# Taking the key products apart around the key sum, and moving small work on ScalarE, GpSimd and VectorE, in an eight-core attention and mixture-of-experts kernel

## The chip, the cores and the metric

The kernel runs on the eight cores of one Trainium2 chip. Every core handles one image of the batch and none of them talks to another. The metric is device time in microseconds (us) of the slowest core. Each core has TensorE (PE, matmuls; its weight loads are shown apart as PEld), VectorE (DVE), ScalarE (ACT), GpSimd (POOL) and SyncE (SP), which issues the transfers. Every engine runs its own list of instructions in order and waits on semaphores.

## What is computed

The reference, cut to what matters:

```
def attention(x):                       # per image: 256 channels, 1024 positions, 8 heads of 32
    Q = elu(wq @ x + bq) + 1;  K = elu(wk @ x + bk) + 1;  V = (wv @ x + bv) / L
    KV = einsum('bhld,bhlv->bhdv', K, V)
    Z = 1 / (einsum('bhld,bhd->bhl', Q, K.sum(positions)) + 1e-6)
    return wo @ (einsum('bhld,bhdv,bhl->bhlv', Q, KV, Z) * L) + bo

x = x + attention(layernorm_over_channels(x))
t = tokens(x);  n = layernorm(t)        # 1024 tokens of 256 channels per image
gates = softmax(n @ W_gate + b_gate)    # 8 experts
w = relu(gates - 0.25 * sigmoid(n @ W_thr + b_thr));  w = w / sum(w)
out = t + sum_e w[:, e] * (n @ W_exp[e] + b_exp[e])
```

## The kernel before

**Tiling.** A core's 1024 tokens are eight tiles of 128 (t = 0 to 7) in four pairs (p = 0 to 3). A prologue of some 34 us makes keys and queries for all pairs; a steady part of eight steps then runs attention output, gate and experts tile by tile.

**Keys.** For each pair PE projects keys into a PSUM bank, VectorE scales them and adds the bias (L684), ScalarE takes the exponential (L499) and VectorE forms the feature map `k_o` (L689). `add_keys(p)` (L993) accumulates the products of the normalised input `n1` with `k_o` over all eight tiles in two accumulators, the halves c = 1 in bank 5 and c = 0 in bank 6. ScalarE copies each half out to `xk` (`products_out`, L513). `sum_keys` (L999) takes the key sum from half 1 alone. `form_kv` (L1006) needs both halves; VectorE masks its result to the heads (`mask_kv`, L740, the value mask), and `form_mix` (L1015) multiplies it with the output weights `wo_c`, which ScalarE makes in two steps (L461, L467). `mix_out` (L518) copies the result.

**Queries.** PE projects them (`project_queries`), VectorE scales (L696), ScalarE takes the exponential (L503), VectorE maps (L701). The denominator needs the product with the key sum: `dot_queries`, on VectorE for pair 0 (L708) and on GpSimd for the others (L354, which reads `k_sum`, copied out by ScalarE at L508). VectorE reduces the product (`denominator_sums`, L722), inverts it (L726, L729), and the queries are scaled (`scale_queries`, L733 on VectorE for pair 0, L360 on GpSimd for others), turned by PE (`turn_queries`, L1030) and copied (`queries_out`, L524). `denominator_sums(0)` writes into bank 6 and so waits until both halves of `xk` are copied; `denominator_sums(1)` waits for GpSimd's `dot_queries(1)`.

**Attention output and experts.** `attend(t)` gives the attention output; VectorE adds the residual `x_res` (`residual`, L750; `x_res` is made by GpSimd, `add_bias`, L341), PE turns the tokens (`turn_tokens`, L1057), ScalarE and VectorE split them in a high and a low part of type fp32r (L539, L766), and `gate` and `experts` multiply high and low parts with the split expert weights. The weights come in eight pieces: ScalarE makes the high part of piece n (`experts_high(n)`, L481, counted by `we_hi_set`), then GpSimd (L347) or VectorE (L652, the pieces in `DVE_PIECES`) the low part (`experts_low(n)`), which waits until `we_hi_set` is n + 1. VectorE makes the gate weights and adds the experts into `acc` (L813); the weights of a tile, stacked in `w_stack` (96 columns), are turned by PE (L1112, in the last tile L1115), copied to `w_turn` and multiplied with the expert biases (L1124).

**Order.** All engine programs are written out by hand as lists of such steps. Each engine executes its list strictly in that order. The low part of any piece must be made before PE reaches its columns: pieces 0 and 1 before `gate(0)`, 2 and 3 before `experts(0, 0)`, 4 and 5 before `experts(0, 1)`, the last two before `experts(0, 2)`. `wo` is loaded behind the first two groups of expert weights.

Of the kernel before, what the change touches and what calls it, by code (L numbers as in the profile page):

```python
# [42 lines left out]
DVE_PIECES = (0, 2)  # L43
# [23 lines left out]
def build(nc, x_cm, x_tm, wk, wq, wv, wv_last, wo, b_rows, b_wide, w_gated, b_exp, out):  # L67
    ctx = ExitStack()
    with ctx:
        def sb(name, shape, dt=F32):  # L70
            return ctx.enter_context(nc.sbuf_tensor(name, shape, dt))
# [7 lines left out]
        def f32(ap):  # L79
            return ap.bitcast(F32)  # L80

        ident = sb("ident", [P, P])
        ones = sb("ones", [P, P])
# [122 lines left out]
        varied_set, n1_gp = sem("varied_set"), sem("n1_gp")  # L206
# [40 lines left out]
        def _(sp):  # L247
# [28 lines left out]
            sp.dma_start(wv_rep[:, :], wv_last).then_inc(ld_wv_last, 16)  # L276
            load_experts(0)
            load_experts(1)
            sp.dma_start(wo_raw[:, :, :], wo).then_inc(ld_wo, 16)
# [10 lines left out]
        def _(gp):  # L290
# [22 lines left out]
            gp.wait_ge(const_set, ROW_CONSTS)  # L313

# [117 lines left out]
            add_bias(1)  # L432
            value_weights()
            experts_low(1)
# [5 lines left out]
            experts_low(7)  # L440
            scale_tokens(0)
            scale_queries(1)
            scale_tokens(1)
            dot_queries(2)
# [4 lines left out]
        def _(act):  # L449
# [60 lines left out]
            def products_out():  # L510
                for n, c in enumerate((1, 0)):
                    act.wait_ge(keys_added, n + 1)
                    act.activation(xk[:, c * C:(c + 1) * C], xk_banks[c][:, 0:C], ACT.Copy).then_inc(xk_set, 1)  # L513
# [84 lines left out]
            projection_biases()  # L598
            normalise(0)
            keys_exp(0)  # L600
# [3 lines left out]
            normalise(2)  # L604
            keys_exp(2)
            keys_exp(3)
            queries_exp(0)
            experts_high(0)
            experts_high(1)
            experts_high(2)  # L610
            experts_high(3)
            queries_exp(1)
            experts_high(4)
            output_weight_means()
            products_out()
            output_weights()
            key_sums_out()
            experts_high(5)
            mix_out()
            experts_high(6)  # L620
            queries_out(0)
# [12 lines left out]
        def _(dve):  # L634
# [293 lines left out]
        def _(pe):  # L928
# [54 lines left out]
            def add_keys(p):  # L983
# [7 lines left out]
                for c in (1, 0):  # L991
# [114 lines left out]
            def turn_weights_out(t):  # L1106
                pe.wait_ge(w_stack_step, 3 * t + 3)
                if t == 0:
                    pe.wait_ge(q_set, PAIRS)
                if t < TILES - 1:  # L1110
# [144 lines left out]
```

## Time and profile before

| | |
|---|---|
| median of 3 runs | 92.89 us (92.7 to 92.92) |
| profiled execution | 93.76 us |
| its span, first to last instruction, slowest core (core 1) | 91.9 us |
| spans of the eight cores | 89.9 to 91.9 us |
| granted TensorE clock of the cores | 0.994 to 1.000 |
| PE busy in core 1 | 86.8 us (94%) |
| VectorE busy | 69.8 us (76%) |
| GpSimd busy | 62.0 us (67%) |
| ScalarE busy | 44.2 us (48%) |

The profiled execution took 93.76 us, of which 91.9 us are the span of its slowest core and 1.86 us lie around it. It is 0.87 us above the median of the runs. All times of single instructions are counted from the start of that span. "Busy" of PE counts matmuls whose ends are modelled, so the distance from one start to the next says more than the duration of one.

### The profile page before, as it was taken

How to read it: one execution, taken by the hardware profiler on the slowest of the kernel's cores; microseconds unless marked ns; L12 is line 12 of the kernel's file. 1: busy time of each engine (PE TensorE's matmuls, PEld its weight loads, DVE VectorE, ACT ScalarE, POOL GpSimd, SP SyncE). 2: the span in 40 equal slices, each digit the busy share in tenths (PEclk: the TensorE clock that was granted, in tenths of full speed). 3: DMA queues.
4: the chain of work that ended last, by engine and by line, in shares of the span. 5: the costliest groups of instructions: out<-in, count | busy, mean ns of one | idle time of the engine just before them, and what ended most of it. 6: DMA issues, size and time to landing. Idle time of an engine off the chain costs nothing.

```text
span 91.9 us, 1713 instructions; the slowest of 8 cores (89.9 to 91.9 us)
## 1 busy us (share of the span) xinstructions
PE 86.8 (94%) x472; PEld 75.0 (82%) x472; DVE 69.8 (76%) x229; ACT 44.2 (48%) x131; POOL 62.0 (67%) x125
## 2 busy tenths in 40 slices
PE   6996999999999999999999999999999999999940
PEld 6983888888788888898888898898899899888840
DVE  1116788999859699899797997895885975989860
ACT  4100746779976767541545355246266156353100
POOL 6600638999999999530689998689838549458600
PEclk9999999999999999999999999999999999999997
DMA  1769999896000000000000101002001001001021
GB/s 31 218 149 307 292 305 312 252 325 254 10 7 0 0 0 0 0 4 0 7 0 0 57 0 56 4 0 64 0 0 57 0 0 57 0 0 57 7 61 57
DMA packets 4379, 6.78 MB, mean 74 GB/s; under 512 B 433, under 2 KB 1809, under 8 KB 4370
## 3 DMA queue, kind: packets, MB, share of 16 engines
q1 hardware_dynamic: 4368, 6.67, 23.4%
q8 instruction: 4, 0.07, 0.3%
q14 instruction: 5, 0.04, 0.2%
q10 hardware_dynamic: 2, 0.00, 0.0%
HBM read 5.62 MB, written 1.05 MB: 73 GB/s over the span
## 4 chain that ended last, share of the span: by engine, by line
PE 72%; DVE 8%; DMA 7%; ACT 5%; issue 2%; SPq 1%; DVEq 0%
PE bank L931 63%; DMA x_in<-in_x_cm 7%; ACT we_hi L481 3%; DVE bank L684 2%; DVE acc_last L865 2%; PE bank L1030 2%; PE bank L1057 2%; ACT q_e L503 1%; PE bank L1124 1%; PE bank L1006 1%; PE bank L1015 1%; ACT wo_c L461 1%; DVE bank L696 1%; PE bank L1112 1%; PE bank L999 1%
## 5 line engine op out<-in xcount | busy, mean ns | idle before, releaser
L931 PE MATMUL bank<-we_hi,n_hi 128*128 128x512 f32 (+2 forms) x82 | 22.8, 359 | 0.0
L931 PE MATMUL bank<-we_hi,n_lo 128*128 128x512 f32 (+2 forms) x82 | 21.8, 347 | 0.0
L931 PE MATMUL bank<-we_lo,n_hi 128*128 128x512 f32 (+2 forms) x82 | 21.6, 345 | 0.0
L931 PEld LDWEIGHTS bank<-we_lo,n_hi 128*128 128x128 f32 x82 | 14.2, 188 | 2.1
L931 PEld LDWEIGHTS bank<-we_hi,n_lo 128*128 128x128 f32 x82 | 14.1, 188 | 2.1
L813 DVE SCALAR_TENSOR_TENSOR acc<-bank,w_scale,acc 128x256 f32<-128x256 f32 x28 | 13.5, 481 | 0.8 <-PE bank L931 0.4
L931 PEld LDWEIGHTS bank<-we_hi,n_hi 128*128 128x128 f32 x82 | 13.2, 189 | 1.0
L534 ACT ACTIVATE square<-x 128x256 f32<-128x256 f32 x8 | 3.4, 419 | 12.0 <-DVE x L750 12.0
L347 POOL TENSOR_TENSOR we_lo<-we_raw,we_hi 128x512 fp32r<-128x512 f32 (+1 forms) x6 | 8.9, 1510 | 0.1
L397 POOL TENSOR_TENSOR triple<-bias_sum,x_in 128x256 f32<-128x256 f32 x7 | 5.2, 737 | 5.3 <-ACT x_in L572 5.2
L539 ACT ACTIVATE n_hi<-bank 128x256 fp32r<-128x256 f32 x8 | 3.1, 386 | 9.7 <-PE bank L1057 9.7
L931 PE MATMUL bank<-q_w,x_in 128*128 128x256 f32 x32 | 7.7, 379 | 0.0
L993 PE MATMUL bank<-k_o,n 128*128 128x256 f32 x32 | 7.2, 379 | 0.0
L993 PEld LDWEIGHTS bank<-k_o,n 128*128 128x128 f32 x32 | 6.1, 190 | 0.8
L931 PEld LDWEIGHTS bank<-q_w,x_in 128*128 128x128 f32 x32 | 5.9, 190 | 0.7
L931 PEld LDWEIGHTS bank<-k_w,x_in 128*128 128x128 f32 x24 | 4.5, 190 | 2.1 <-issue 1.5
L931 PE MATMUL bank<-k_w,x_in 128*128 128x256 f32 x24 | 5.4, 382 | 0.7 <-DMA x_in<-in_x_cm 0.7
L385 POOL TENSOR_TENSOR pair_sum<-x_in 128x256 f32<-128x256 f32 x7 | 5.1, 735 | 1.2 <-ACT x_in L555 1.2
L402 POOL TENSOR_TENSOR y<-acc,triple 128x256 f32<-128x256 f32 x7 | 5.2, 736 | 1.0
L317 POOL TENSOR_SCALAR var<-stats 128x2 f32<-128x2 f32 x4 | 0.8, 211 | 7.2 <-DVE stats L661 7.0
L391 POOL TENSOR_TENSOR bias_sum<-pair_sum,x_in 128x256 f32<-128x256 f32 x7 | 5.2, 738 | 0.0
L341 POOL TENSOR_TENSOR x_res<-x_tok,b_og 128x512 f32<-128x512 f32 x4 | 5.1, 1285 | 0.0
(138 smaller groups left out, 193.2 us busy)
## 6 DMA issues: line engine op xcount, KB each, us to landing
we_raw<-in_w_gated SPq DMA_DIRECT2D x3, 512.0 KB, 11.4
x_in<-in_x_cm SPq DMA_DIRECT2D x4, 256.0 KB, 6.9
x_tok<-in_x_tm SPq DMA_DIRECT2D x4, 256.0 KB, 8.3
out_x<-y SPq DMA_DIRECT2D x8, 128.0 KB, 2.0
we_raw<-in_w_gated SPq DMA_DIRECT2D x1, 522.0 KB, 9.9
wkq_t<-in_wk SPq DMA_DIRECT2D x1, 256.0 KB, 2.7
wkq_t<-in_wq SPq DMA_DIRECT2D x1, 256.0 KB, 8.3
wv_t<-in_wv SPq DMA_DIRECT2D x1, 256.0 KB, 8.5
```

What stands on the lines that cost most here:

```text
L341: gp.tensor_tensor(x_res[:, pair(p)], x_tok[:, pair(p)], b_o.unsqueeze(1).to_broadcast([P, 2, C]), ALU.add).then_inc(x_res_set, 1)
L347: gp.tensor_tensor(we_lo[:, k, cols], we_raw[:, k, cols], f32(we_hi[:, k, cols]), ALU.subtract).then_inc(we_lo_gp, 1)
L385: gp.tensor_tensor(pair_sum[:, :], scaled[:, t % 2, 0], scaled[:, t % 2, 1], ALU.add).then_inc(pair_set, 1)
L391: gp.tensor_tensor(bias_sum[:, :], pair_sum[:, :], scaled7[:, t % 2], ALU.add).then_inc(bias_sum_set, 1)
L397: gp.tensor_tensor(triple[:, :], bias_sum[:, :], b_term[:, t % 2], ALU.add).then_inc(triple_set, 1)
L402: gp.tensor_tensor(y[:, t], acc[:, t % 2], triple[:, :], ALU.add).then_inc(y_set, 1)
L481: act.activation(we_hi[:, k, padded(GROUPS[g])], we_raw[:, k, padded(GROUPS[g])], ACT.Copy).then_inc(we_hi_set, 1)
L534: act.activation(square[:, :], x2[:, i], ACT.Square, accum_out=power[:, i:i + 1]).then_inc(power_set, 1)
L539: act.activation(flat(n2_hi[:, t % 2]), p_tn[:, 0:C], ACT.Copy).then_inc(n2_hi_set, 1)
L813: dve.scalar_tensor_tensor(acc[:, i], psum, w_scale[:, i, e:e + 1], acc[:, i] if base is None else base, ALU.mult, ALU.add).then_inc(acc_s ...
L931: m = pe.matmul(to, a, b, start=first and n == 0, stop=last and n == len(terms) - 1)
L993: last = pe.matmul(xk_banks[c][:, 0:C], n1[:, t, half(c)], k_o[:, t], start=t == 0, stop=t == TILES - 1)
```

## The change

On PE, half 1 of pairs 2 and 3 is accumulated first, then half 0 of pair 2, then the key sum, then half 0 of pair 3. Both tiles of `project_queries(2)` now stand between `form_kv` and `form_mix`. On ScalarE, `products_out` is two separate steps; the copy of half 1, the second query exponential and the output weights stand ahead of the copy of half 0, and most high pieces stand behind the copy of the key sum. On VectorE `mask_kv` and the low piece 2 are moved behind `scale_queries(0)`, and piece 0 goes to GpSimd, where `add_bias(1)` moves from ahead of the pieces to behind them. `wo` is loaded before the expert weights. The turn of the gate weights becomes an ordinary fp32r matmul with a copy of the identity in that type, made once by GpSimd.

```diff
-DVE_PIECES = (0, 2)
+DVE_PIECES = (2,)
...
             sp.dma_start(wv_rep[:, :], wv_last).then_inc(ld_wv_last, 16)
+            sp.dma_start(wo_raw[:, :, :], wo).then_inc(ld_wo, 16)
             load_experts(0)
             load_experts(1)
-            sp.dma_start(wo_raw[:, :, :], wo).then_inc(ld_wo, 16)
...
             gp.wait_ge(const_set, ROW_CONSTS)
+            gp.tensor_copy(ident_r[:, :], ident[:, :]).then_inc(ident_r_set, 1)
...
-            add_bias(1)
             value_weights()
+            experts_low(0)
             experts_low(1)
...
-            experts_low(7)
             scale_tokens(0)
             scale_queries(1)
+            experts_low(7)
             scale_tokens(1)
+            add_bias(1)
             dot_queries(2)
...
-            def products_out():
-                for n, c in enumerate((1, 0)):
-                    act.wait_ge(keys_added, n + 1)
-                    act.activation(xk[:, c * C:(c + 1) * C], xk_banks[c][:, 0:C], ACT.Copy).then_inc(xk_set, 1)
+            def products_out(c):
+                act.wait_ge(keys_added, 2 - c)
+                act.activation(xk[:, c * C:(c + 1) * C], xk_banks[c][:, 0:C], ACT.Copy).then_inc(xk_set, 1)
...
+            keys_exp(0)
             normalise(0)
-            keys_exp(0)
...
             normalise(2)
+            output_weight_means()
             keys_exp(2)
...
+            queries_in(1)
             queries_map(0)
-            queries_in(1)
-            experts_low(0)
             queries_map(1)
-            experts_low(2)
             dot_queries(0)
-            mask_kv()
             denominator_sums(0)
             invert_denominators(0)
             scale_queries(0)
+            mask_kv()
+            experts_low(2)
             denominator_sums(1)
...
-                    pe.transpose(p_be[0:STACK, 0:P], f32(w_stack[:, t % 2]), ident[:, :]).then_inc(w_turned, 1)
+                    pe.matmul(p_be[0:STACK, 0:P], w_stack[:, t % 2], ident_r[:, :], start=True, stop=True).then_inc(w_turned, 1)
...
-            add_keys(2)
-            add_keys(3)
+            add_keys(2, (1,))
+            add_keys(3, (1,))
+            add_keys(2, (0,))
             sum_keys()
+            add_keys(3, (0,))
             form_kv()
-            project_queries(2, 1)
+            project_queries(2)
             form_mix()
-            project_queries(2, 1, 1)
             turn_queries(0)
```

ScalarE before, from the first query exponential to the high piece behind the key sum; bank 5 and bank 6 are halves 1 and 0, bank 4 holds the key sum, and each `we_hi` row is a piece or two:

```order
L503 ACTIVATE q_e<-bank0,neg_one 128x512
L481 ACTIVATE we_hi<-we_raw 128x522 x2
L481 ACTIVATE we_hi<-we_raw 128x512 x2
L503 ACTIVATE q_e<-bank1,neg_one 128x512
L481 ACTIVATE we_hi<-we_raw 128x512
L461 ACTIVATE wo_c<-wo_raw 128x256 x2
L513 ACTIVATE xk<-bank5 128x256
L513 ACTIVATE xk<-bank6 128x256
L467 ACTIVATE wo_c<-wo_raw,wo_c 128x256 x2
L508 ACTIVATE k_sum<-bank4 128x256
L481 ACTIVATE we_hi<-we_raw 128x512
```

ScalarE in the changed kernel, from the first half of the output weights on:

```order
L464 ACTIVATE wo_c<-wo_raw 128x256 x2
L502 ACTIVATE k_e<-bank2,neg_one 128x512
L502 ACTIVATE k_e<-bank3,neg_one 128x512
L484 ACTIVATE we_hi<-we_raw 128x522
L506 ACTIVATE q_e<-bank0,neg_one 128x512
L484 ACTIVATE we_hi<-we_raw 128x522
L515 ACTIVATE xk<-bank5 128x256
L506 ACTIVATE q_e<-bank1,neg_one 128x512
L470 ACTIVATE wo_c<-wo_raw,wo_c 128x256 x2
L515 ACTIVATE xk<-bank6 128x256
L511 ACTIVATE k_sum<-bank4 128x256
L484 ACTIVATE we_hi<-we_raw 128x512 x3
```

Before, pieces 0 to 4 stand ahead of the copies of `xk` and of the key sum; now only pieces 0 and 1 do, and pieces 2, 3 and 4 stand behind the copy of the key sum.

GpSimd before, from the last normalised pair on (`we_lo` rows are low pieces 1, then 3 and 4, then 5 to 7):

```order
L328 TENSOR_SCALAR n1<-x_tok,rstd1,shift1 128x255 x2
L341 TENSOR_TENSOR x_res<-x_tok,b_og 128x512
L334 TENSOR_TENSOR wv_t<-wv_t,wv_rep 128x256
L335 TENSOR_TENSOR wv_t<-wv_t,wv_rep 127x256
L347 TENSOR_TENSOR we_lo<-we_raw,we_hi 128x522
L347 TENSOR_TENSOR we_lo<-we_raw,we_hi 128x512 x2
L354 TENSOR_TENSOR q_dot<-q_o,k_sum 128x512
L347 TENSOR_TENSOR we_lo<-we_raw,we_hi 128x512 x3
L368 TENSOR_SCALAR var2<-power 128x1
```

GpSimd in the changed kernel, the same stretch (pieces 0 and 1, 3 and 4, 5 and 6, then 7):

```order
L330 TENSOR_SCALAR n1<-x_tok,rstd1,shift1 128x255 x2
L336 TENSOR_TENSOR wv_t<-wv_t,wv_rep 128x256
L337 TENSOR_TENSOR wv_t<-wv_t,wv_rep 127x256
L349 TENSOR_TENSOR we_lo<-we_raw,we_hi 128x522 x2
L349 TENSOR_TENSOR we_lo<-we_raw,we_hi 128x512 x2
L356 TENSOR_TENSOR q_dot<-q_o,k_sum 128x512
L349 TENSOR_TENSOR we_lo<-we_raw,we_hi 128x512 x2
L370 TENSOR_SCALAR var2<-power 128x1
```

A 522-column piece has taken the place of the `x_res` step ahead of `dot_queries(1)`, and one piece less stands directly behind it.

VectorE before, from the second low piece to the first residual:

```order
L652 TENSOR_TENSOR we_lo<-we_raw,we_hi 128x512
L708 TENSOR_TENSOR q_dot<-q_o,bank4 128x512
L740 TENSOR_TENSOR kv<-bank7,mask 128x256
L722 TENSOR_REDUCE bank6<-q_dot 128x16
L726 TENSOR_SCALAR den_e<-bank6 128x16
L729 RECIPROCAL z<-den_e 128x16
L733 TENSOR_TENSOR qz<-q_o,z 128x512
L722 TENSOR_REDUCE bank6<-q_dot 128x16
L696 SCALAR_TENSOR_TENSOR bank2<-bank2,rstd1,b_kq1 128x256 x2
L726 TENSOR_SCALAR den_e<-bank6 128x16
L729 RECIPROCAL z<-den_e 128x16
L750 SCALAR_TENSOR_TENSOR x2<-bank4,mean1,x_res 128x256
```

VectorE in the changed kernel, the same stretch:

```order
L711 TENSOR_TENSOR q_dot<-q_o,bank4 128x512
L725 TENSOR_REDUCE bank6<-q_dot 128x16
L729 TENSOR_SCALAR den_e<-bank6 128x16
L732 RECIPROCAL z<-den_e 128x16
L736 TENSOR_TENSOR qz<-q_o,z 128x512
L743 TENSOR_TENSOR kv<-bank7,mask 128x256
L655 TENSOR_TENSOR we_lo<-we_raw,we_hi 128x512
L725 TENSOR_REDUCE bank6<-q_dot 128x16
L699 SCALAR_TENSOR_TENSOR bank2<-bank2,rstd1,b_kq1 128x256 x2
L729 TENSOR_SCALAR den_e<-bank6 128x16
L732 RECIPROCAL z<-den_e 128x16
L753 SCALAR_TENSOR_TENSOR x2<-bank4,mean1,x_res 128x256
```

The mask and the low piece now stand between the scaled queries of pair 0 and the second denominator sum, which itself still stands ahead of the first residual.

## Rows read from the trace of the kernel before

**Rows 1.** The page: busy time by engine, and the chain's shares.

```profile
PE 86.8 (94%) x472; PEld 75.0 (82%) x472; DVE 69.8 (76%) x229; ACT 44.2 (48%) x131; POOL 62.0 (67%) x125
...
PE 72%; DVE 8%; DMA 7%; ACT 5%; issue 2%; SPq 1%; DVEq 0%
```

**Rows 2.** Timeline of PE, prologue: start us, us, line, operation, count [idle before].

```profile
16.40 3.62 PE L931 MATMUL bank<-q_w,x_in 128*128 128x256 f32 x16
19.85 5.34 PE L993 MATMUL bank<-k_o,n 128*128 128x256 f32 x24
25.41 0.70 PE L999 MATMUL bank<-xk,last_row 128*128 128x256 f32 x2 [0.21 <-ACT xk L513]
...
32.64 0.38 PE L1057 MATMUL bank<-ident,x 128*128 128x128 f32 x2
```

**Rows 3.** Timeline of ScalarE, 18 to 28 us.

```profile
18.84 1.47 ACT L499 ACTIVATE k_e<-bank,neg_one 128x512 f32<-128x512 f32 x2 [0.72 <-DVE bank L684]
...
20.99 2.20 ACT L481 ACTIVATE we_hi<-we_raw 128x522 fp32r<-128x522 f32 x4
23.09 0.68 ACT L503 ACTIVATE q_e<-bank,neg_one 128x512 f32<-128x512 f32 x1
...
24.98 0.65 ACT L513 ACTIVATE xk<-bank 128x256 f32<-128x256 f32 x2
...
26.93 0.39 ACT L508 ACTIVATE k_sum<-bank 128x256 f32<-128x256 f32 x1 [0.51 <-DVE q_dot L708]
```

**Rows 4.** Timeline of GpSimd, single low pieces and the query product.

```profile
22.91 1.80 POOL L347 TENSOR_TENSOR we_lo<-we_raw,we_hi 128x522 fp32r<-128x522 f32 x1
...
27.59 1.26 POOL L354 TENSOR_TENSOR q_dot<-q_o,k_sum 128x512 f32<-128x512 f32 x1
...
28.82 1.72 POOL L347 TENSOR_TENSOR we_lo<-we_raw,we_hi 128x512 fp32r<-128x512 f32 x1
...
31.87 1.28 POOL L347 TENSOR_TENSOR we_lo<-we_raw,we_hi 128x512 fp32r<-128x512 f32 x1
```

**Rows 5.** Timeline of VectorE, 26 to 33 us.

```profile
26.21 0.69 DVE L708 TENSOR_TENSOR q_dot<-q_o,bank 128x512 f32<-128x512 f32 x1 [0.95 <-PE bank L999]
...
28.59 0.82 DVE L733 TENSOR_TENSOR qz<-q_o,z 128x512 f32<-128x512 f32 x1
29.33 0.68 DVE L722 TENSOR_REDUCE bank<-q_dot 128x16 f32<-128x512 f32 x1
29.92 0.87 DVE L696 SCALAR_TENSOR_TENSOR bank<-bank,rstd,b_kq 128x256 f32<-128x256 f32 x2
...
30.90 0.25 DVE L729 RECIPROCAL z<-den_e 128x16 f32<-128x16 f32 x1
31.98 0.48 DVE L750 SCALAR_TENSOR_TENSOR x<-bank,mean,x_res 128x256 f32<-128x256 f32 x1 [0.83 <-PE bank L931]
```

**Rows 6.** Timeline of all engines in step 1, where PE waits for VectorE.

```profile
47.29 0.99 DVE L813 SCALAR_TENSOR_TENSOR acc<-bank,w_scale,acc 128x256 f32<-128x256 f32 x2
...
47.81 0.51 PE L931 MATMUL bank<-we_hi,n_hi 128*128 128x256 f32 x2
```

**Rows 7.** Timeline of PE around a turn of gate weights, step 3.

```profile
62.48 0.40 PE L931 MATMUL bank<-we_hi,n_lo 128*128 128x256 f32 x2
62.72 0.27 PE L1112 MATMUL bank<-ident,w_stack 128*96 128x128 f32 x1
...
63.30 0.63 PE L931 MATMUL bank<-we_lo,n_hi 128*128 128x512 f32 x2
63.76 0.62 PE L931 MATMUL bank<-we_hi,n_lo 128*128 128x512 f32 x2
```

**Rows 8.** Transfers: kind, count, KB each, us from issue to landing.

```profile
we_raw<-in_w_gated SPq DMA_DIRECT2D x1, 522.0 KB, 9.9
...
wo_raw<-in_wo SPq DMA_DIRECT2D x1, 256.0 KB, 11.0
```

**Rows 9.** Busy time by stretch: stretch, us, PE, PEld, DVE, ACT, POOL, clock, DMA.

```profile
86.00:91.90 5.90, 2.44 (x20) 2.20 (x18) 2.81 (x6) 0.00 (x0) 0.77 (x2) 0.91 0.15 46
```

More of the change, by code:

```diff
@@ L82, in build @@
         ident = sb("ident", [P, P])
+        ident_r = sb("ident_r", [P, P], F32R)
         ones = sb("ones", [P, P])
@@ L205, in build @@
         const_set, ones_set, pad_set = sem("const_set"), sem("ones_set"), sem("pad_set")
-        varied_set, n1_gp = sem("varied_set"), sem("n1_gp")
+        varied_set, n1_gp, ident_r_set = sem("varied_set"), sem("n1_gp"), sem("ident_r_set")
         w_pair_set, w_mean_done, w_set_in = sem("w_pair_set"), sem("w_mean_done"), sem("w_set_in")
@@ L604, in _ @@
             normalise(2)
+            output_weight_means()
             keys_exp(2)
             keys_exp(3)
+            experts_high(0)
             queries_exp(0)
-            experts_high(0)
             experts_high(1)
+            products_out(1)
+            queries_exp(1)
+            output_weights()
+            products_out(0)
+            key_sums_out()
             experts_high(2)
             experts_high(3)
-            queries_exp(1)
             experts_high(4)
[L614 to L617, printed above, removed]
+            mix_out()
             experts_high(5)
-            mix_out()
+            queries_out(0)
             experts_high(6)
-            queries_out(0)
             mix_high()
@@ L981, in project_queries, with add_keys @@
                     project(t, 1, q_banks[p], q_projected)
-            def add_keys(p):
+            def add_keys(p, columns=(1, 0)):
                 if p == 0:
@@ L990, in add_keys @@
                 pe.wait_ge(k_set, p + 1)
-                for c in (1, 0):
+                for c in columns:
                     for t in (2 * p, 2 * p + 1):
@@ L1109, in turn_weights_out @@
                     pe.wait_ge(q_set, PAIRS)
+                    pe.wait_ge(ident_r_set, 1)
                 if t < TILES - 1:
                     need(pe, b_term_set, t)
-                    pe.transpose(p_be[0:STACK, 0:P], f32(w_stack[:, t % 2]), ident[:, :]).then_inc(w_turned, 1)
+                    pe.matmul(p_be[0:STACK, 0:P], w_stack[:, t % 2], ident_r[:, :], start=True, stop=True).then_inc(w_turned, 1)
                 else:
                     pe.wait_ge(q_turn_lo_set, PAIRS - 1)
-                    pe.transpose(p_tq[0:STACK, 0:P], f32(w_stack[:, t % 2]), ident[:, :]).then_inc(w_turned, 1)
+                    pe.matmul(p_tq[0:STACK, 0:P], w_stack[:, t % 2], ident_r[:, :], start=True, stop=True).then_inc(w_turned, 1)
             def expert_biases(t):
```

## The prediction

> **What bounds the kernel now.** I read the page first. PE is busy 94% of the span and carries 72% of the chain that ended last [rows 1], so a microsecond counts only if it moves PE, or moves an engine that PE then waits for. Next I read PE's timeline in the prologue. The 24 passes of the key products start at 19.85 us; a pass of 256 columns takes 0.2155 us (the 16 query passes from 16.40 to 19.85), so PE is free at 25.02 us, and the key sum starts at 25.41, waiting for `xk` [rows 2]. That is the one clear gap there, 0.39 us, and its reason stands on ScalarE: both halves of `xk` are copied from 24.98 on [rows 3]. Third, I followed what `turn_tokens(0)` at 32.64 needs: the residual, which VectorE starts at 31.98, 0.83 us after it was free [rows 5]. So VectorE has 0.83 us of slack there and no more. Last, I looked at where PE waits later. In step 1 the expert matmul at 47.81 starts when the addition that began at 47.29 has ended (0.48 us for one of the two) [rows 6]. VectorE works almost without a pause from the first residual to there, so what delays that residual comes through to PE whole.
>
> **Key halves and key sum.** The PE work is the same, in another order: 8 passes for pair 1 end at 19.85 + 1.72 = 21.57, the eight of half 1 at 23.30, half 0 of pair 2 at 24.16. The copy of half 1 can start at 23.5 (some 0.2 after the last pass's slot) and is done at 23.9, before PE needs it. The key sum takes 24.16 to 24.59 instead of 25.41 to 25.9. Half 0 of pair 3 ends at 25.45, its copy runs 25.68 to 26.06. The gap of 0.39 us is gone, and the product on VectorE no longer starts at 26.21 [rows 5] but at about 25.1. This gain is real, but it has to survive the rest.
>
> **ScalarE.** The first half of the output weights (two copies, 0.8 us) goes into the pause of 0.72 us that ends at 18.84, in which ScalarE waited for VectorE [rows 3]. It needs `wo` at 18.0. The first expert group is issued at 8.81 and lands 9.9 us later, at 18.7; `wo` landed 11.0 us after 10.14, at 21.1 [rows 8]. One place of 256 KB in the queue is about 1.1 us (from the group ahead of it to `wo`), so `wo` now lands near 17.6 and the first group near 19.8, ahead of its use at 20.3. Cost nil; if `wo` came 1 us late, 0.6 us would be lost on the third key exponential.
>
> What follows is the heart of the matter. ScalarE now does pieces 0 and 1 and the first query exponential until 22.0, then waits for half 1 until 23.5. Behind that wait stands the second query exponential: 23.8 to 24.5 instead of 23.09 to 23.77 [rows 3]. VectorE maps at 24.5 and starts the product at 25.1, done 25.8. ScalarE copies half 0 at 25.68 and the key sum at 25.95, and only then comes to pieces 2 and 3, at 0.53 us each (four in 2.10 [rows 3]) from 26.23: piece 3 is ready at 27.4. Before it was ready at 23.1.
>
> **GpSimd.** Its list is strict: pieces 0, 1, 3, 4, then `dot_queries(1)`. Pieces 0 and 1 run 21.7 to about 24.7; without `x_res` ahead (1.27 us) they start early. Then it waits 2.7 us for piece 3. A low piece takes 1.28 us alone (31.87), and 1.72 us at 28.82, where VectorE's scaled queries of 28.59, both operands in SBUF, run beside it; the longest takes 1.80 [rows 4, 5]. Now piece 3 starts beside the scaled queries (27.3 to 28.1), piece 4 meets VectorE's moved piece 2; I take 1.72 for both, with 1.28 and 1.80 as bounds. GpSimd: 27.4 + 2 × 1.72 = 30.85, the product 1.26 more [rows 4], 32.1 (31.2 to 32.3 by the bounds). It was 28.85.
>
> The Trainium skill, "SBUF — State Buffer", section "Who interferes with whom", says that a VectorE instruction with two SBUF inputs and a GpSimd instruction that reads SBUF lock each other out whole, whoever comes first. By that rule VectorE's piece 2 would queue behind piece 3 and piece 4 behind piece 2, some 0.3 us more than my sum. The trace agrees as far as it goes, since 1.72 is about 1.28 plus the 0.59 us that VectorE still had to run.
>
> **VectorE.** `mask_kv` (0.34) and piece 2 (0.7) behind the scaled queries end by 29.2 to 30. `denominator_sums(1)`, which started at 29.33 [rows 5], now waits for GpSimd until 32.15. Everything behind it is held: the sum 0.59 us, the scaling of pair 2 0.79, the inversion 0.44 (starts 29.33, 29.92, 30.71 and the reciprocal's end 31.15 [rows 5]), then the residual at 32.15 + 1.85 = 34.0. It was 31.98: 2.0 us later, after using up the 0.83.
>
> **PE in between.** `form_kv` ends near 26.6, both tiles of queries at 28.3, `form_mix` waits for the mask (28.5), `attend(0)` for the query copy that stands behind piece 5 (31.1 instead of 30.82), and PE is through its queue at 32.85. It then waits 1.7 us for the residual. `turn_tokens(0)` starts 34.0 + 0.48 + 0.05 = 34.5 instead of 32.64 [rows 2]: 1.9 us late. All that comes after has the same order and moves with it: the gate (pieces 0 and 1 are long there), `experts(0, 2)` near 39.8 against piece 7 ready by about 38.6, `x_res` of pair 1 at 40.7 against a residual at 44.8, the product of pair 2 at 42 against a sum at 43.7. These covers have 1.2 us or more; if piece 7 lost its cover, PE would wait once more. Moving the other small steps thus costs nothing, and `keys_exp(0)` ahead of `normalise(0)` neither, as `n1` is used at 14.67 and ready at 13.1.
>
> **The turn of the gate weights.** A turn costs its slot: from 62.72 to 63.30 is 0.58 us for the turn and two passes of 512 columns; two such passes take 0.46 (63.30 to 63.76), which leaves 0.11 to 0.12 [rows 7]. The fp32r passes take 0.12 us at 256 columns (62.48 to 62.72 for two) and 0.23 at 512 [rows 7], so a straight line gives 0.06 at 128 columns. The trace shows no such pass that short: the bounds are 0.06 and 0.12, a gain of 0.05 or nothing each. There are eight turns; the first lies before 47.81, where VectorE decides, so seven count: 0.35 us gained at 0.06, which I take, as the line through both rows points there, or nothing. One cast of the identity on GpSimd near 4.3 us lies in its pause until 9.26.
>
> The Trainium skill, "TensorE: Matmul & The Clock Gate", section "Back-to-back issue gap", gives about 81 ns for a sustained pass of 128 columns with its weight load. An estimate from that is 0.2 us gained in place of 0.35; no row here shows it.
>
> **Sum.** +1.9 - 0.35 = +1.55 us. On the profiled execution of 93.76 us that is 95.3; the profiled one stands 0.87 us over the median, so for the median 92.89 + 1.55 = 94.4. With short pieces (31.2 instead of 32.1) PE is 1.0 late and it is 92.89 + 1.0 - 0.35 = 93.5. With pieces of 1.80 PE is 2.05 late, and with turns that gain nothing it is 94.9.
>
> **Rivals.** (A) *GpSimd's wait hides*: ScalarE reaches piece 3 early enough (some 3 us earlier than I find) that `dot_queries(1)` ends before VectorE needs it, about 29.5. Then PE keeps only the small waits for the mask and the query copy, +0.2, less 0.35: 92.7, no change that can be told. For it: ScalarE is busy only 48%. Against: piece 3 stands behind the key sum's copy in a strict list. (B) *The gap closes and nothing replaces it*: the key sum comes 0.8 us earlier, PE keeps the 0.39, also the turns, 92.89 - 0.39 - 0.35 = 92.1, faster. It needs VectorE to keep its 0.83 us of slack as well; it decides at a `dot_queries(1)` done by 30.2, since 30.2 + 1.85 is 32.0. (C) *The clock falls in the new wait.* PE would stand idle 1.7 us. The granted clock is 1.00 in the stretches before, where PE never stops that long, and 0.91 in the last one, in which PE stops at 88.44 [rows 9]. If PE came back at 1.2 instead of 2.4 GHz for 3 us, 1.5 more are lost: 95.9.
>
> **How the numbers follow.** Forecast 94.4, chance 0.80, own range 93.5 to 94.9. Rival A 0.08, rival B 0.08, rival C 0.04. Every case but A and B is slower. A measurement of this kernel tells about 0.3% (0.28 us) from no change. Hence faster 0.08, same 0.08, slower 0.84. The range 93.2 to 95.2 leaves out A, B and C, and reaches 0.3 us beyond the bounds of the pieces at either end, since the start of piece 3 is itself worked out over seven steps.
>
> **What would show it.** Right: GpSimd idle some 2.5 us ahead of a low piece near 27.4, released by ScalarE; VectorE idle 2 us or more ahead of the second reduction, released by GpSimd's `q_dot`; PE idle near 33 us, released by VectorE's residual; a key sum near 24.2 without a wait; turns with a slot near 0.06. Wrong: a residual before 32.5, or a PE that runs through 33 us without a pause. Then rival A or B holds and my reading of GpSimd's list was at fault.

## The result, and the profile after

| | kernel before | changed kernel |
|---|---|---|
| median, us | 92.91 | 95.36 |
| ratio (95% interval) | | 1.025 (1.022 to 1.028) |
| profiled execution, us | 93.76 | 95.1 |
| its span, slowest core, us | 91.9 (core 1) | 93.3 (core 6) |
| mean granted clock | 1.00 | 1.00 |

The change costs 2.5%, some 2.3 us; 92.91 times the ratio is 95.2. In two of the six runs of the changed kernel two cores had a granted clock of 0.89 and the time was over 100 us; such slow runs are left out of the ratio, and the medians of the others are 92.80 and 95.14 us. One execution's span contains a start that differs from core to core, so from here on times are also counted from a mark: the first row of TensorE's key accumulations, `bank<-k_o,n`, at 14.67 us in the kernel before and at 14.55 in the changed one. They are written with a plus. From the mark on, the eight cores of one execution agree within 0.1 us, with a core or two 0.1 to 0.5 us off in five of the kernels below.

TensorE, changed kernel, core 6, timeline of the prologue (start us, us, line, operation, count, and in brackets the idle time before and what ended it). It answers to [rows 2].

```profile
14.55 1.89 PE L995 MATMUL bank<-k_o,n 128*128 128x256 f32 x8
...
24.04 0.59 PE L1001 MATMUL bank<-xk,last_row 128*128 128x256 f32 x2
24.47 1.03 PE L995 MATMUL bank<-k_o,n 128*128 128x256 f32 x4
25.34 1.35 PE L1008 MATMUL bank<-xk,wv_t 128*128 128x128 f32 x8
26.52 1.89 PE L933 MATMUL bank<-q_w,x_in 128*128 128x256 f32 x8
28.38 1.11 PE L1017 MATMUL bank<-wo_c,kv 128*128 128x258 f32 x4
...
30.98 1.14 PE L933 MATMUL bank<-mix,q_turn 128*128 128x258 f32 x4 [0.18 <-ACT q_turn L526]
31.95 1.02 PE L933 MATMUL bank<-q_w,x_in 128*128 128x256 f32 x4
34.27 0.44 PE L1059 MATMUL bank<-ident,x 128*128 128x128 f32 x2 [1.29 <-DVE w_row L755]
```

The key sum runs without a wait, 1.22 us nearer to the mark in the middle of the eight cores, as the change is built. The first tokens are turned at 34.27, +19.72, where it was 32.64, [rows 2], +17.97 on that core and +17.87 in the middle of the eight. The same stretch on the three engines ahead of that wait, ScalarE, GpSimd and VectorE in turn, answers to [rows 3 to 5]:

```profile
23.38 0.38 ACT L515 ACTIVATE xk<-bank 128x256 f32<-128x256 f32 x1 [1.57 <-PE bank L995]
...
25.82 0.38 ACT L511 ACTIVATE k_sum<-bank 128x256 f32<-128x256 f32 x1
26.08 1.67 ACT L484 ACTIVATE we_hi<-we_raw 128x512 fp32r<-128x512 f32 x3
```

```profile
27.31 3.46 POOL L349 TENSOR_TENSOR we_lo<-we_raw,we_hi 128x512 fp32r<-128x512 f32 x2 [3.35 <-ACT we_hi L484]
30.73 1.28 POOL L356 TENSOR_TENSOR q_dot<-q_o,k_sum 128x512 f32<-128x512 f32 x1
31.95 2.50 POOL L349 TENSOR_TENSOR we_lo<-we_raw,we_hi 128x512 fp32r<-128x512 f32 x2
```

```profile
27.26 0.69 DVE L736 TENSOR_TENSOR qz<-q_o,z 128x512 f32<-128x512 f32 x1
...
28.20 1.43 DVE L655 TENSOR_TENSOR we_lo<-we_raw,we_hi 128x512 fp32r<-128x512 f32 x1
32.04 0.69 DVE L725 TENSOR_REDUCE bank<-q_dot 128x16 f32<-128x512 f32 x1 [2.41 <-POOL q_dot L356]
...
33.79 0.42 DVE L753 SCALAR_TENSOR_TENSOR x<-bank,mean,x_res 128x256 f32<-128x256 f32 x1
```

Read from the bottom: the residual waits for nobody but its own queue, the reduction ahead of it waited 2.41 us for GpSimd's product, the product stood behind two pieces that took 3.46 us, and these waited 3.35 us for ScalarE, whose three pieces stand behind the copy of the key sum. That is the chain of the forecast, link by link.

At the end of the program there is something that the forecast does not have. Of the kernel before, the last pair of matmuls and the last addition:

```profile
88.04 0.40 PE L931 MATMUL bank<-we_hi,n_lo 128*128 128x256 f32 x2
```

```profile
88.55 0.48 DVE L865 SCALAR_TENSOR_TENSOR y<-bank,w_scale,acc_last 128x256 f32<-128x256 f32 x1
```

and of the changed kernel:

```profile
89.68 0.40 PE L933 MATMUL bank<-we_hi,n_lo 128*128 128x256 f32 x2
```

```profile
90.54 0.48 DVE L868 SCALAR_TENSOR_TENSOR y<-bank,w_scale,acc_last 128x256 f32<-128x256 f32 x1 [0.43 <-DVE acc_last L868]
```

The addition starts 0.51 us behind the pair before and 0.86 us after, on all eight cores. I call that the end gap. The bracket names VectorE's own result as the releaser, which only says that nothing else in the trace released it later.

### The profile page after: what moved, and what is told of

It reads as the page before. It is cut to its first block, busy times and chain, and to the rows that moved or that the text cites. A ratio compares the mean times of both kernels' runs of the same rounds, so it can differ in the third digit from the quotient of the medians.

```text
span 93.3 us, 1715 instructions; the slowest of 8 cores (92.4 to 93.3 us)
## 1 busy us (share of the span) xinstructions
PE 87.4 (94%) x472; PEld 75.3 (81%) x472; DVE 68.9 (74%) x228; ACT 43.9 (47%) x131; POOL 62.9 (67%) x127
## 3 DMA queue, kind: packets, MB, share of 16 engines
HBM read 5.62 MB, written 1.05 MB: 71 GB/s over the span
## 4 chain that ended last, share of the span: by engine, by line
PE 79%; DVE 5%; DMA 4%; POOL 4%; issue 2%; ACT 2%; SPq 0%; DVEq 0%
PE bank L933 64%; PE bank L995 7%; DMA x_in<-in_x_cm 4%; POOL we_lo L349 2%; DVE acc_last L868 2%; PE bank L1059 2%; PE bank L1032 1%; POOL q_dot L356 1%; ACT we_hi L484 1%; PE bank L1127 1%; PE bank L961 1%; PE bank L954 1%; DVE bank L699 1%; DVE bank L725 1%; DVE y L868 1%
## 5 line engine op out<-in xcount | busy, mean ns | idle before, releaser
L349 POOL TENSOR_TENSOR we_lo<-we_raw,we_hi 128x512 fp32r<-128x512 f32 (+1 forms) x7 | 9.8, 1420 | 3.3 <-ACT we_hi L484 3.3
```

The costliest lines, as they stand in the source:

```text
L349: gp.tensor_tensor(we_lo[:, k, cols], we_raw[:, k, cols], f32(we_hi[:, k, cols]), ALU.subtract).then_inc(we_lo_gp, 1)
```

## Experiments

Every kernel was timed beside the kernel before on the same chip in five rounds. In the table, marks are the middle values over the eight cores of the profiled execution: `form_mix`, `turn_tokens(0)`, the start of the last pair of matmuls, the end gap, and the start of the last addition.

| | mix | tokens | last pair | gap | addition | ratio (95%) |
|---|---|---|---|---|---|---|
| before | 13.00 | 17.87 | 73.28 | 0.51 | 73.78 | |
| changed | 13.84 | 19.71 | 75.13 | 0.86 | 75.99 | 1.025 (1.022 to 1.028) |
| e1 | 13.01 | 17.87 | 73.22 | 0.51 | 73.73 | 0.999 (0.996 to 1.002) |
| e2 | 13.84 | 19.71 | 75.17 | 0.88 | 76.05 | 1.020 (1.016 to 1.024) |
| e3 | 14.49 | 18.92 | 74.30 | 0.86 | 75.16 | 1.018 (1.013 to 1.023) |
| e4 | 13.99 | 18.42 | 73.79 | 0.86 | 74.65 | 1.006 (1.003 to 1.009) |
| e5 | 13.84 | 19.71 | 75.03 | 0.51 | 75.54 | 1.015 (1.013 to 1.017) |
| e6 | 13.01 | 18.56 | 73.97 | 0.88 | 74.85 | 1.013 (1.009 to 1.016) |
| e7 | 13.84 | 19.26 | 74.87 | 0.86 | 75.73 | 1.020 (1.018 to 1.022) |
| e8 | 14.17 | 19.03 | 74.44 | 0.51 | 74.95 | 1.012 (1.010 to 1.014) |
| e9 | 12.85 | 18.60 | 73.95 | 0.51 | 74.45 | 1.008 (1.005 to 1.011) |
| e10 | 12.84 | 18.61 | 74.36 | 0.50 | 74.86 | 1.010 (1.008 to 1.012) |
| e11 | 13.01 | 17.87 | 73.30 | 0.68 | 73.97 | 0.998 (0.994 to 1.001) |
| e12 | 12.84 | 18.60 | 74.42 | 0.51 | 74.92 | 1.017 (1.012 to 1.022) |
| e13 | 12.84 | 17.70 | 73.50 | 0.51 | 74.01 | 1.006 (1.002 to 1.009) |
| e14 | 13.84 | 19.71 | 75.03 | 0.86 | 75.88 | 1.023 (1.021 to 1.025) |
| e15 | 13.00 | 17.86 | 73.30 | 0.51 | 73.81 | 1.000 (0.998 to 1.002) |
| e16 | 12.84 | 17.58 | 73.78 | 0.51 | 74.29 | 1.010 (1.006 to 1.013) |
| e17 | 12.84 | 17.70 | 73.11 | 0.51 | 73.61 | 1.000 (0.997 to 1.003) |
| e18 | 12.84 | 17.71 | 72.96 | 0.51 | 73.46 | 0.997 (0.993 to 1.000) |

The changed kernel loses 1.84 us by `turn_tokens(0)`, nothing more by the last pair of matmuls (75.13 - 73.28 = 1.85), and 0.35 in the end gap: 2.2 in all, against 2.3 by the ratio, whose interval reaches from 2.0 to 2.6 us.

### The turn of the gate weights: e1 and e2

e1 is the kernel before with the turn alone, e2 the changed kernel without it:

```
-pe.transpose(p_be[0:STACK, 0:P], f32(w_stack[:, t % 2]), ident[:, :])
+pe.matmul(p_be[0:STACK, 0:P], w_stack[:, t % 2], ident_r[:, :], start=True, stop=True)
```

> The kernel before with only the turn of the gate weights made an ordinary fp32r matmul. If a pass of 128 columns takes 0.06 us (the straight line of the prediction) seven turns gain 0.05 us each: ratio 0.996. If it costs as much as the fp32 turn, 1.000. If it costs more than the records of PE show (in the changed kernel the last addition starts 0.86 us after the last recorded matmul pair, before it was 0.50), the time is 0.3 to 0.4 us longer: ratio 1.004.

> The changed kernel with only the turn undone. If the wait for the second denominator product is the whole loss, the ratio stays at 1.025 or, with a gain of the turn of 0.05 us each, rises to 1.029. If the turn costs 0.3 to 0.4 us, the ratio falls to 1.021 and the last addition starts 0.50 us after the last matmul pair again.

The last pair comes 0.06 us earlier with the turn in the one and 0.04 in the other, and neither ratio is outside what the intervals allow for no difference. Seven turns give 0.05 us together. In the changed kernel, core 6, a turn with the passes behind it:

```profile
78.48 0.22 PE L1115 MATMUL bank<-ident_r,w_stack 128*96 128x128 f32 x1
```

The expert pair behind it starts at 78.54 and the next at 79.05: a slot of 0.57 us, less 0.46 for a pair of 512 columns as in [rows 7], is 0.11. The straight line through 512 and 256 columns does not go on to 128. The prediction's lower estimate, 0.2 us gained, is missed as well. The next pass does start 0.06 us behind the turn, as the line has it, but the one after that comes 0.28 us later and not 0.23, so a slot has to be counted over the passes behind it too.

### The chain through GpSimd: e3 and e4

e3 puts ScalarE's pieces 2 and 3 back ahead of the first copy; e4 puts GpSimd's product ahead of its pieces 3 and 4:

```
 experts_high(1)
+experts_high(2)
+experts_high(3)
 products_out(1)
...
 key_sums_out()
-experts_high(2)
-experts_high(3)
```

```
 experts_low(1)
+dot_queries(1)
 experts_low(3)
 experts_low(4)
-dot_queries(1)
```

> The changed kernel with the high pieces 2 and 3 put ahead of the copy of half 1 on ScalarE, where it waits 1.57 us. My theory: GpSimd's wait of 3.35 us for piece 3 goes, its product for pair 1 ends near 29, VectorE's wait of 2.41 us ahead of the second reduction goes to 0.3 or less, PE runs through 33 us, and 1.6 us or more come back: ratio 1.005 to 1.009. The rival, that the loss lies in PE's new order or in the mask behind the scaled queries: ratio stays above 1.018.

> The changed kernel with GpSimd's query product for pair 1 put ahead of the low pieces 3 and 4. My theory: the product ends near 27.5 us, VectorE does not wait for it, and the time falls as in the run with the pieces ahead, unless the low pieces come late for the first experts: piece 4 near 33 us, 5 near 34.5, 6 near 36, all ahead of PE's need. Ratio 1.005 to 1.009. The rival (piece 3's late high part matters in itself, for the first expert matmuls): ratio stays above 1.018.

Either one takes the wait of 2.41 us off VectorE and the wait of 1.29 us off TensorE. e4 brings `turn_tokens(0)` from 19.71 to 18.42 and wins 1.3 of the 2.2 us; e3 wins 0.8, half of the 1.6 us that its theory had, with a ratio at the edge of its rival's. So the order of GpSimd's list is the largest single term. With the product ahead, 0.55 us are still lost by `turn_tokens(0)`: `form_mix` starts 0.99 us later than in the kernel before, and VectorE's residual waits for TensorE again, 0.78 us. e3 wins less because `form_mix` is later still, and VectorE, e3, core 1, says why:

```profile
27.71 1.35 DVE L736 TENSOR_TENSOR qz<-q_o,z 128x512 f32<-128x512 f32 x1
28.98 0.41 DVE L743 TENSOR_TENSOR kv<-bank,mask 128x256 f32<-128x256 f32 x1
```

The scaled queries took 0.69 us in the changed kernel and 1.35 here. GpSimd's piece 4 starts at 27.24 here, ahead of them; in the changed kernel piece 3 started at 27.31, just behind. The mask product, which `form_mix` needs, stands behind `qz` in the changed order, so it pays. The rival had named this mask, and it holds in part.

### One moved piece, and the key order alone: e6 and e8

e6 is the kernel before with the low part of piece 0 on GpSimd, ahead of piece 1 (and `DVE_PIECES = (2,)`). e8 is the kernel before with only this on TensorE:

```
-add_keys(2)
-add_keys(3)
+add_keys(2, (1,))
+add_keys(3, (1,))
+add_keys(2, (0,))
 sum_keys()
+add_keys(3, (0,))
```

> The kernel before, with the low part of piece 0 alone moved from VectorE to GpSimd, ahead of the other pieces; nothing else of the change. VectorE's list has 228 instructions then. Theory P: the gap ahead of the last addition grows from 0.50 to about 0.86 us although the prologue is that of before, and the time rises by about 0.4 us by the gap alone. In the prologue VectorE loses 0.7 us of work, GpSimd gains 1.3 us: its product for the queries of pair 1 stood at 27.59 after waiting for its inputs, so it may come 0 to 1.3 us later; at 1.3 the time rises by up to 0.5 us more. Rival: gap 0.50 and a ratio of 1.000 to 1.005.

> The kernel before with only TensorE's accumulations of keys taken apart, so that the key sum stands between the two halves; ScalarE's, VectorE's and GpSimd's lists are those of before. Theory (the key order is a gain that the moves around it give back): ScalarE's list has pieces and two weight means ahead of the copy, so that the first copy of xk may start no earlier than before: at most 0.2 us are won, and the ratio is 0.998 to 1.001. Rival (the order of keys is itself worth the 0.4 us that TensorE no longer waits for the key sum): ratio 0.996.

The piece costs 0.69 us by `turn_tokens(0)`, and GpSimd does not lie on the path by its own length. VectorE's `qz` does, TensorE's turn of the queries waits for it:

```profile
28.72 1.64 DVE L734 TENSOR_TENSOR qz<-q_o,z 128x512 f32<-128x512 f32 x1
```

```profile
30.41 0.66 PE L1030 MATMUL bank<-ident,qz 128*128 128x128 f32 x4 [0.69 <-DVE qz L734]
```

GpSimd's product began at 28.54, just ahead of it.

e8 contradicts both of its theories. I had 0 to 0.4 us won; it loses 1.17. Its key sum still waits, 1.05 us, since ScalarE's copy of the first half stands behind a piece and the weight means (it starts at 25.00; in the changed kernel, by the mark, it could have started at 23.5):

```profile
25.42 0.70 PE L999 MATMUL bank<-xk,last_row 128*128 128x256 f32 x2 [1.05 <-ACT xk L513]
25.95 1.03 PE L993 MATMUL bank<-k_o,n 128*128 128x256 f32 x4
```

and the last four key passes, 0.86 us of work, now lie behind that wait. The key order pays only when ScalarE is at the copy in time. So the move of ScalarE's pieces, with which the chain through GpSimd begins, is what the first part of the change needs: in e9 below, which has it, `form_mix` starts 0.15 us earlier than in the kernel before.

### VectorE and GpSimd: e7, e9, e13

e7 is the changed kernel with VectorE's piece 2 behind `tokens_low(0)`:

> The changed kernel with VectorE's one low piece (piece 2) moved behind the low part of the first tokens, out of the stretch in which GpSimd works on pieces 3 and 4. Theory L (a VectorE operation with two SBUF inputs and a GpSimd operation hold each other up): GpSimd's two pieces take 2.5 us there instead of 3.46, the product for the queries of pair 1 starts about 0.8 us earlier (29.9 instead of 30.73), turn_tokens(0) comes 0.8 us earlier, and the time falls by 0.5 to 0.8 us to a ratio of 1.017 to 1.020; VectorE's 1.43 us for the piece becomes about 0.7 where it stands alone. Rival (the durations are those of the operations, no holding): GpSimd's pieces stay at 3.46, the wait on the product stays, and the ratio is 1.025 or worse, as the piece now lies on VectorE's path to the second tile.

GpSimd's two pieces take 3.00 us instead of 3.46 (not 2.5), and `turn_tokens(0)` comes 0.45 us earlier (not 0.8). GpSimd's two pieces alone would take 2.56; what is left above that goes with `qz`, which lies beside piece 3 in both. So the direction of theory L held and its size was half. VectorE's piece takes 0.68 us in its new place, 1.43 in the old. At the last pair only 0.26 of the 0.45 us is left.

e9 is e4 with the idle VectorE instruction of e5 (below) and, on ScalarE, VectorE and TensorE, in this order:

```
 mix_out()
-experts_high(5)
 queries_out(0)
-experts_high(6)
+experts_high(5)
 mix_high()
+experts_high(6)
...
 denominator_sums(0)
+mask_kv()
 invert_denominators(0)
 scale_queries(0)
-mask_kv()
...
-project_queries(2)
+project_queries(2, 1)
 form_mix()
+project_queries(2, 1, 1)
 turn_queries(0)
```

> The changed kernel with GpSimd's product for pair 1 ahead of pieces 3 and 4, VectorE's mask between the first head sums and their reciprocals, ScalarE's query copy ahead of piece 5, TensorE's four remaining query passes behind form_mix as in the kernel before, and the idle VectorE instruction. Counted from the first of the 24 key passes of each core. Theory (the loss is the product's place, the mask behind qz, and the position of the last addition, 1.3 + 0.6 + 0.4 us): form_mix starts about 0.4 us earlier than in the kernel before instead of 0.8 later, turn_tokens(0) 0.2 to 0.5 us earlier than before, the gap ahead of the last addition is 0.50, and the ratio is 0.995 to 0.999. Rival (GpSimd, now with four pieces in a row, hands the scale of the first tokens over late): form_mix as above, but gate(0) and the last pair of matmuls only as early as before or later, ratio 1.000 to 1.005.

`form_mix` is earlier than in the kernel before, as expected, and the first tokens are 0.73 us later, which neither theory had. VectorE's timeline, core 7:

```profile
27.49 1.78 DVE L737 TENSOR_TENSOR qz<-q_o,z 128x512 f32<-128x512 f32 x1
29.18 1.76 DVE L656 TENSOR_TENSOR we_lo<-we_raw,we_hi 128x512 fp32r<-128x512 f32 x1
30.87 0.68 DVE L726 TENSOR_REDUCE bank<-q_dot 128x16 f32<-128x512 f32 x1
```

with GpSimd beside it without a pause:

```profile
26.21 1.28 POOL L357 TENSOR_TENSOR q_dot<-q_o,k_sum 128x512 f32<-128x512 f32 x1 [2.13 <-ACT k_sum L512]
27.44 2.96 POOL L350 TENSOR_TENSOR we_lo<-we_raw,we_hi 128x512 fp32r<-128x512 f32 x2
```

Two VectorE operations that take 0.68 and 0.69 us alone take 3.54 together, and the reduction with one SBUF input keeps its 0.68. e13 tests that by a wait on GpSimd and a move on VectorE:

```
 dot_queries(1)
+gp.wait_ge(qz_dve, 1)
 experts_low(3)
...
 scale_queries(0)
-experts_low(2)
...
 tokens_low(0)
+experts_low(2)
```

> The kernel e9 with VectorE's and GpSimd's operations that read two SBUF tiles kept apart: VectorE's piece 2 stands behind the low part of the first tokens, and GpSimd waits until VectorE's qz of pair 0 is done before it begins piece 3 (in e9, qz took 1.78 us and piece 2 1.76 us beside GpSimd, where each took 0.69 alone). Theory L (they hold each other up, and that is what e9 still lacks): qz takes 0.69 us, the residual of the first tile comes 0.5 to 0.9 us earlier and waits for TensorE again, turn_tokens(0) stands 17.7 to 18.0 us after the first recorded key row (18.6 in e9, 17.87 in the kernel before), and the ratio falls from 1.008 to 1.000 or 1.003. Rival (the long durations are the operations' own, or GpSimd's later pieces are missed): qz stays above 1.5 us, or qz is short and the last pair of matmuls is still no earlier than e9's, ratio 1.005 to 1.010.

```profile
27.25 0.69 DVE L738 TENSOR_TENSOR qz<-q_o,z 128x512 f32<-128x512 f32 x1
27.86 0.69 DVE L727 TENSOR_REDUCE bank<-q_dot 128x16 f32<-128x512 f32 x1
...
31.29 0.48 DVE L755 SCALAR_TENSOR_TENSOR x<-bank,mean,x_res 128x256 f32<-128x256 f32 x1 [1.02 <-PE bank L936]
```

`qz` is back at 0.69, VectorE waits for TensorE again, and the tokens are turned at +17.70, 0.9 us earlier than in e9 and 0.17 earlier than in the kernel before. That settles the hold: only GpSimd's wait can have moved it, since piece 2 stands behind `qz` in both. How the 0.9 us divide between that wait and the move of piece 2 is not shown. GpSimd waits on purpose for 0.77 us here, and by the marks the kernel is faster for it; the ratios, 1.006 and 1.008, are too close to tell, and 1.006 misses the theory's 1.000 to 1.003. But only 0.45 of the 0.9 us is left at the last pair, because TensorE now waits 0.29 us for the late piece 2:

```profile
34.23 0.73 PE L936 MATMUL bank<-we_hi,n_hi 128*128 128x512 f32 x2 [0.29 <-DVE we_lo L657]
```

The Trainium skill, "SBUF — State Buffer", section "Who interferes with whom", has VectorE's second SBUF port pair shared with GpSimd under an exclusive lock. The 0.69 against 1.78 us for `qz`, and the reduction's unchanged 0.68, agree with it.

### The end gap: e5, e11, e14, e15

The changed VectorE list is one instruction shorter, 228 instead of 229. e5 adds an idle one in front, e14 the same one behind the last addition, e11 and e15 put one and three in front of the list of before.

```
+dve.memset(spare[:, :], 0.0)
 dve.memset(cen_n[:, :], -1.0 / C).then_inc(ones_set, 1)
```

> The changed kernel with one idle instruction more in VectorE's list (a memset of an unused 1-column tile, as the first instruction, where VectorE has nothing to do), which brings the count from 228 back to the 229 of the kernel before. Theory P (the last addition starts late for a reason that lies in the position of the instruction in VectorE's list): its start comes 0.50 us behind the last recorded pair of matmuls again, not 0.86, and the ratio to the kernel before falls from 1.025 by about 0.004, to 1.021. Rival (the gap belongs to something else that the change made, for instance the later accumulations): gap 0.86 and ratio 1.025 as they were.

> The changed kernel with the idle VectorE instruction as the very last one, behind the last addition, instead of the very first as in e5. The list has 229 instructions, but the last addition is number 228. Theory (its place counted from the list's start decides): gap 0.86 us and the ratio of the changed kernel, 1.025. Rival (the length of the whole list decides, or how far the addition stands from its end): gap 0.50 us and the ratio of e5, 1.015 to 1.021.

> The kernel before with the idle VectorE instruction added as its first, 230 in all. If only the 228-instruction list has the late last addition, the gap is 0.50 us and the ratio 1.000. If the late issue recurs at other counts as well, the gap is again 0.86 and the ratio 1.004. If the idle instruction is itself worth something (it was worth 0.12 us ahead of the last matmuls in e5), the ratio is 0.999.

> The kernel before with three idle VectorE instructions as its first, 232 in all; the last addition, number 228 in the changed kernel (gap 0.86), 229 in the kernel before (0.50) and 230 with one idle instruction (0.68), is number 232. If its place in the list decides, the gap takes yet another value or one of these three, between 0.50 and 0.90 us, and the time moves with it: ratio 1.000 to 1.004. If the change of the gap is tied to the instructions just ahead of it and not to the place, it is 0.50.

The addition as number 228 has a gap of 0.86 to 0.88 (changed, e2, e3, e4, e6, e7, e14), as 229 of 0.50 to 0.51 (before, e1, e5, e8 to e10, e12, e13, e16 to e18), as 230 of 0.68, as 232 of 0.51. e14 has 229 instructions and 0.86, so the place counted from the start decides, not the length. e6, without the rest of the change, shows that no other part of the change is needed.

The late start is not tied to the last addition, though. The additions ahead of it follow each other every 0.52 us. Where the addition is number 228 the extra pause, 0.39 to 0.41 us, is ahead of it. In e11 it is ahead of the last but one, number 229, and is 0.20 us, and the last follows at the usual distance (core 0):

```profile
88.31 0.48 DVE L866 SCALAR_TENSOR_TENSOR acc_last<-bank,w_scale,acc_last 128x256 f32<-128x256 f32 x1 [0.24 <-DVE acc_last L866]
88.83 0.48 DVE L866 SCALAR_TENSOR_TENSOR y<-bank,w_scale,acc_last 128x256 f32<-128x256 f32 x1
```

Where the addition is number 229 the pause is 0.04 us ahead of it, and in e15 0.04 us ahead of number 230. So one pause stands near one place of the list, numbers 228 to 230, and its size differs from list to list. The last transfer of the instruction queue, q14, moves with the list too: it starts 1.5 to 1.8 us behind the last pair where the addition is number 228, 0.8 to 1.2 where it is 229 or 230, and 0.1 to 0.2 where it is 232, on every core. The fetching of VectorE's own instructions is therefore the nearest candidate for the cause, but no run varies it, and the cause stays open.

The ratio of e5 is 0.010 below that of the changed kernel, where the marks make it 0.005; the two come from different comparisons, and the rest is not explained. e5 and e14 also share 0.10 us at the last pair, which is not the gap; both have the spare tile, but so has e11, which shows no such gain over the kernel before, and the reason is open.

### Getting the key order for nothing: e10, e12, e16, e17, e18

e10 is e9 with GpSimd's scale of the first tokens and of pair 1 ahead of piece 6; e12 is e10 with the low part of piece 0 on VectorE in its wait of 1.58 us; e16 is e13 with TensorE's last four query passes behind `turn_tokens(0)`.

> The kernel e9 with GpSimd's scale of the first tokens and of the queries of pair 1 ahead of the low piece 6, and the scale of the second tokens ahead of piece 7. If the rival of e9 holds, this one wins what e9 lacks (about 0.3 to 0.5 us) and comes to 0.995 to 0.997; if the first theory holds, both are equal within 0.1 us.

> The kernel e10 without the idle instruction, but with the low part of piece 0 on VectorE again, between queries_map(0) and queries_map(1), where the changed kernel's VectorE waits 1.58 us for ScalarE. VectorE then has 229 instructions. Theory: the gap is 0.50 by the count alone, the piece lies in the wait (0.7 to 1.4 us of it, with GpSimd's piece 1 beside it), GpSimd has 1.27 us less to do, and the time equals e10 or is up to 0.2 us less. Rival (the two operations hold each other up beyond the wait): queries_map(1) starts late and the time is 0.1 to 0.3 us above e10.

> The kernel e13 with TensorE's last four query passes behind turn_tokens(0) instead of ahead of it. If theory L holds and the residual is early, TensorE's own queue is what delays the first tokens: turn_tokens(0) comes 0.3 to 0.7 us earlier than in e13, and the ratio is 0.995 to 1.000. If the residual is the bound, both are equal within 0.1 us, and if the low pieces on GpSimd are the next bound, turn_tokens(0) is earlier and the last pair of matmuls is not.

e10 and e16 miss. e12 does by the marks what its theory says: a gap of 0.51, the piece in 1.03 us of the wait, the end 0.06 us behind e10's; but its ratio is 0.007 above e10's, and no mark shows why. e10 and e12 both lose 0.4 us against e9 behind the tokens: TensorE stands 0.45 us ahead of the last expert group of step 0, and GpSimd has the low part of piece 7 only at 39.07 (e10, core 4), behind its wait of 1.18 us for the first power. e16 turns the tokens 0.12 us earlier and ends 0.28 later: the four passes had covered TensorE's wait for the residual, which shows as 0.58 us now.

e17 is e13 with piece 2 directly behind `denominator_sums(1)`, in VectorE's two waits; e18 is e17 with GpSimd's `scale_tokens(0)` ahead of piece 6.

> The kernel e13 with VectorE's low piece 2 moved once more, into the two waits for TensorE that e13 shows on VectorE (0.48 us ahead of queries_in(2), 1.02 us ahead of the first residual): directly behind the head sums of pair 1. Theory (e13 still lacks 0.2 to 0.3 us because its piece 2 comes 0.29 us late for the experts of step 0): the piece takes up to 1.43 us beside GpSimd but lies in 1.5 us of waits, turn_tokens(0) stays at +17.70 from the first recorded key row, TensorE's wait of 0.29 us on the piece is gone, the last pair of matmuls comes at +73.1 to +73.3 (e13 73.50, the kernel before 73.28), and the ratio is 0.998 to 1.001. Rival (VectorE's chain becomes the bound again, as in e9): turn_tokens(0) at +17.9 to +18.3, ratio 1.003 or more.

> The kernel e17 with GpSimd's scale of the first tokens ahead of the low piece 6. In e17 the scale may come 0.5 us later than in e13, since GpSimd's piece 3 is held beside VectorE's piece 2. If that scale is what the first gate waits for, e18 is 0.2 to 0.5 us faster than e17; if nothing waits for it, both are equal within 0.1 us; if piece 6 is then late for the last group of experts, as in e10, e18 is 0.2 to 0.4 us slower.

```profile
28.49 1.39 DVE L657 TENSOR_TENSOR we_lo<-we_raw,we_hi 128x512 fp32r<-128x512 f32 x1
...
31.32 0.48 DVE L755 SCALAR_TENSOR_TENSOR x<-bank,mean,x_res 128x256 f32<-128x256 f32 x1 [0.29 <-PE bank L936]
```

That is e18, core 2: the piece is held to 1.39 us and costs nothing, since a wait for TensorE is still left behind it. e17 has the time of the kernel before. In it the first gate waits 0.39 us for GpSimd's scale, and e18 removes that wait; it wins 0.15 us more. By the marks e18 ends 0.32 us ahead of the kernel before, and its ratio is 0.997, with an interval of 0.993 to 1.000 that ends at no change. One such interval among eighteen kernels is weak evidence, and e17, 0.17 us ahead by the marks, has a ratio of 1.000. If any of these kernels beats the kernel before, it is e18, and by little.

## Why the prediction missed

I said 94.4 us, with 93.2 to 95.2. The ratio puts the changed kernel at 95.2 beside the 92.91 of before, its median is 95.36; the direction and the main mechanism held, the time did not.

- **GpSimd's list, and what it holds up: held.** Forecast: product done at 32.1, residual at 34.0, turn at 34.5, 1.9 us late. Measured: 32.01, 33.79, 34.27, and 1.84 late counted from the mark. The pieces took 3.46 us together against 2 × 1.72 = 3.44. Two lengths that the sum does not use were off: GpSimd waited 3.35 us and not 2.7, TensorE 1.29 and not 1.7.
- **Turn of the gate weights, -0.35: failed.** It was taken from a straight line through passes of 256 and 512 columns. e1 and e2 give -0.05 for all turns together. This term alone puts the forecast at 94.7. The bound of no gain was in the text, and I chose the other end against nothing but the line.
- **Sum: a term was missing.** The last addition starts 0.35 us later than its inputs allow. I took everything behind `turn_tokens(0)` to move with it, and that holds to 0.01 us as far as the last matmul and fails for the last VectorE instruction. The piece that left VectorE's list was given no price there. This term brings 94.7 to 95.1. With both right the sum is 1.84 - 0.05 + 0.35 = 2.14 on 92.9, which is 95.05. The 0.2 us up to 95.2 lie inside the ratio's interval and are not explained.
- **VectorE's piece 2 beside GpSimd.** The text treated the overlap as a longer piece on GpSimd, which was enough for this kernel. The close fit is in part luck: the check of 1.72 against 1.28 + 0.59 gives 1.87, and the 0.3 us more that the paragraph on the lock adds did not come. The sum took 0.7 us for VectorE's own piece 2, which took 1.43; here that cost nothing. In e3, e6 and e9 `qz` stretches by 0.7 to 1.1 us over its 0.69 in the same way, and there it costs time.
- **Rivals.** A and B are out: GpSimd's wait did not hide, and something took the gap's place. C is out: the granted clock is 1.00, the level of 2.4 GHz, in the windows 30 to 33, 33 to 36 and 36 to 40 us, through and behind the wait of 1.29 us. Its price assumed 3 us at the lower level, and no row showed that length. That the gap of 0.39 us was a gain of its own, as B has it, is true only with ScalarE's order changed too: e8 loses 1.17 us.

## What to carry to other kernels

When a copy is moved forward in a strict list, follow what it was moved past to the next engine's list, and put the urgent product there ahead of the work that can wait; that one line was worth 1.3 us here. A VectorE operation with two SBUF inputs beside a GpSimd operation of the same kind cost up to 1.1 us here, on whichever engine came second, so place them where the later engine has slack, or let GpSimd wait. A term taken from a line drawn past its last row deserves its no-gain end as the value until a run shows otherwise.

## What I had not expected of the hardware

- A pause in VectorE's list that depends on place: its last addition starts 0.86 us behind the matmuls as number 228, 0.51 as 229, 0.68 as 230, 0.51 as 232, the same on all eight cores and in twenty kernels. One idle instruction at the front of the changed kernel, which costs nothing there, takes 0.35 us off the gap.
- An fp32r pass of 128 columns that turns a tile has the slot of the fp32 transpose, 0.11 us, hardly less than the 0.12 of a pass of 256 columns.
- Work taken from VectorE and given to an idle GpSimd made VectorE slower (e6): 0.7 us off its list, 0.95 us on its `qz` (1.64 on core 5, 0.69 alone).
